# The gate's exponential and the copies of turned weights: their order in ScalarE's program

### Which function is being tuned?

```python
xt = layernorm(x).reshape(-1, 256)          # 4096 tokens
scores = softmax(xt @ gate_w.T)             # over 8 experts
idx = top_k(scores + gate_b, 2)[1]
weights = take_along_axis(scores, idx)
cw = sum(one_hot(idx, 8) * weights[..., None], axis=1)
h1 = einsum('td,efd->etf', xt, w1) + b1[:, None, :]
h3 = einsum('td,efd->etf', xt, w3) + b3[:, None, :]
y = einsum('etf,edf->etd', swiglu(h1 * h3), w2) + b2[:, None, :]
routed = einsum('te,etd->td', cw, y)
out = x + routed + shared_expert(xt)
```

### Which lines change?

In the last batch ScalarE waits for the shifted logits (`g_step` 2) and takes the exponential directly behind `keep_xn`, ahead of the first three weight copies of that batch, instead of between the third and the fourth. Nothing else is changed.

```diff
                 for b in range(B):
                     keep_xn(b)
+                    if b == B - 1:
+                        act.wait_ge(g_step, 2)
+                        nc.scalar.activation(expg, shift, ACT.Exp).then_inc(exp_done, 1)
                     keep_weights(b, range(NXP))
                     if b + 1 < B:
                         norm_sqrt(nc, act, k, mv, sd, mv_done, sd_done, b + 1)
-                    else:
-                        act.wait_ge(g_step, 2)
-                        nc.scalar.activation(expg, shift, ACT.Exp).then_inc(exp_done, 1)
                     keep_weights(b, range(NXP, G))
                     if b + 2 < B:
                         keep_o(b + 2)
                 keep_weights(NE, range(G))
```

### What does the profiler show before the change?

The page is one execution under the profiler, slowest core; times in us unless marked ns, Lnnn a source line. Parts: engine busy times, 40 slices in busy tenths (PEclk is TensorE's granted clock), DMA queues, the critical chain, the costliest instruction groups (busy, mean ns, idle before and its releaser), DMA issues. The chain is left out here.

```text
span 1869.4 us, 39159 instructions
## 1 busy us (share of the span) xinstructions
PE 1683.5 (90%) x10116; PEld 1016.4 (54%) x10117; DVE 1345.8 (72%) x3881; ACT 1032.4 (55%) x2063; POOL 591.6 (32%) x702
## 2 busy tenths in 40 slices
PE   4885899999969979999999999968689999999998
PEld 3543455555546656665565656547545455555554
DVE  3665777777626769999999999824554487877883
ACT  1233466766735659999999999924322122222221
POOL 2011022122216421132213213046267255555541
PEclk8997799999989999999999999989789999999999
DMA  3999455555447762434433432258523233333334
GB/s 126 251 276 252 89 110 108 99 112 101 71 141 232 233 206 79 107 68 104 104 82 89 100 97 62 58 173 284 175 84 92 76 52 56 55 55 56 56 51 124
DMA packets 357199, 221.83 MB, mean 119 GB/s; under 512 B 219189, under 2 KB 332734, under 8 KB 357054
## 3 DMA queue, kind: packets, MB, share of 16 engines
q1 hardware_dynamic: 327302, 152.78, 32.1%
q0 software_dynamic: 28032, 66.61, 15.4%
q10 hardware_dynamic: 1792, 1.57, 0.4%
HBM read 142.82 MB, written 80.81 MB: 120 GB/s over the span
## 5 line engine op out<-in xcount | busy, mean ns | idle before, releaser
L747 DVE CUSTOM_DVE_ANT_0 xa_neg<-xa_sc,kx_bias 128x512 f32<-128x512 f32 x512 | 336.4, 687 | 43.6 <-PE xa_sc L702 35.1
L794 ACT ACTIVATE xa_prob<-xa_neg,xa_nmax 128x512 f32<-128x512 f32 x512 | 352.6, 723 | 11.4 <-DVE xa_nmax L747 8.4
L712 PE MATMUL xa_ptp<-k_ident,xa_prob 128*128 128x128 f32 x2048 | 312.7, 275 | 3.3 <-ACT xa_prob L794 2.0
L712 PEld LDWEIGHTS xa_ptp<-k_ident,xa_prob 128*128 128x128 f32 x2048 | 249.6, 141 | 67.2 <-issue 22.9
L1067 DVE CUSTOM_DVE_ANT_0 sa_neg<-sa_sc,kf_causal 128x128 f32<-128x128 f32 (+3 forms) x512 | 231.9, 489 | 73.3 <-PE sa_sc L989 65.3
L2012 PE MATMUL ff_hp<-xk_w,ff_xgT 128*128 x576 | 259.1, 593 | 0.0
L1102 ACT ACTIVATE sa_pT<-sa_ring 128x512 f32<-128x512 f32 (+3 forms) x512 | 201.0, 444 | 101.4 <-PE sa_ring L1028 92.8
L702 PE MATMUL xa_sc<-hx_ks,hx_qs 96*128 96x512 bf16 x512 | 197.7, 387 | 7.5 <-PEq L80 7.4
L780 ACT COPY xa_pT<-xa_ptp 128x512 f32<-128x512 f32 x320 | 183.3, 573 | 0.0
L989 PE MATMUL sa_sc<-hs_ks,hs_qs 96*128 96x128 bf16 (+3 forms) x512 | 154.4, 314 | 9.3 <-PEq L80 7.4
L2012 PEld LDWEIGHTS ff_hp<-xk_w,ff_xgT 128*128 128x128 f32 x576 | 103.9, 191 | 103.2 <-issue 103.2
(11 more groups left out here) (242 smaller groups left out, 2925.6 us busy)
## 6 DMA issues: line engine op xcount, KB each, us to landing
scratch_qkv<-ps_qkv SPq DMA_DIRECT2D x32, 384.0 KB, 3.0
scratch_parts<-ps_parts POOLq DMA_DIRECT2D x28, 384.0 KB, 3.9
scratch_parts<-pc_parts POOLq DMA_DIRECT2D x28, 384.0 KB, 2.7
ps_src<-scratch_qkv SPq DMA_DIRECT2D x64, 128.0 KB, 4.5
kx_mask<-in_mask_Bx1xSxS_ik_dram SPq DMA_DIRECT2D x8, 1024.0 KB, 7.3
rt_raw<-in_L_ffn_w_dram SPq DMA_DIRECT2D x16, 512.0 KB, 5.2
hx_qs<-scratch_parts SPq DMA_DIRECT2D x32, 192.0 KB, 2.9
hx_qs<-scratch_parts SPq DMA_DIRECT2D x96, 64.0 KB, 2.7
```

The costliest lines, as they stand in the source:

```text
L712: last = nc.tensor.transpose(ptp[:, i % NPT, kt * P:(kt + 1) * P], prob[:, i % NP_, kt * P:(kt + 1) * P], k["ident"][:])
L747: nc.vector.tensor_tensor_reduce(out=neg[:, j % NA], in0=sc[:, bank_of(j)], in1=bias[:, t], scale=-1.0, scalar=HUGE, op0=ALU.add, op1=ALU. ...
L794: nc.scalar.activation(prob[:, j % NP_], neg[:, j % NA], ACT.Exp, bias=nmax[:, j % NM:j % NM + 1], scale=-1.0).then_inc(prob_done, 1)
```

### How long did it take before?

| | us |
|---|---|
| median of 3 runs | 1870.53 (1865.97 to 1879.51) |
| profiled execution, its time | 1870.95 |
| profiled execution, its span | 1869.4 |
| TensorE (PE) busy | 1683.5 (90%) |
| VectorE (DVE) busy | 1345.8 (72%) |
| ScalarE (ACT) busy | 1032.4 (55%) |
| GpSimd (POOL) busy | 591.6 (32%) |
| VectorE's first gate operation (L1667) starts | 1329.58 |
| feed-forward stage's first matmul (L1947) starts | 1364.00 |

### What was predicted before the run?

VectorE's serial routing chain was taken to bound the routing stage. A stage gain of 7.3 to 9.0 us plus perhaps 1 to 2 us by clock, likeliest sum 8.5 us, gave 1862 us, range 1855 to 1868.

### Faster or slower?

Run time stayed within half a per cent, down by 0.32%.

Over 20 executions of each, the kernel went from a median of 1874.44 us to 1868.46 us: a ratio of 0.9968 with a 95% interval of 0.9956 to 0.998, which is 6.0 us, or 3.7 to 8.2 us of 1874.44. The median of before stands 3.9 us above the one from which the forecast started, 1870.53 us, which came from 3 executions.

A forecast was written before the change was run, and what follows sets the result against it.

The forecast's parts named there:

- That VectorE's routing chain ends the stage, and that ScalarE's program order holds it up: Routing stage: VectorE's serial chain sets its end; its sum of exponentials waits 9.55 us for ScalarE, whose weight copies stand first.
- The size of the wait, from one sample, 7.7 to 9.0 us earlier: Last batch's gate: the sum of exponentials starts at 1331.0 to 1332.3 instead of 1340.01 us, 7.7 to 9.0 us earlier.
- The starting level: Whole kernel: the time before the change from which the forecast set out, 1870.53 us, a median of 3 executions.
- The clock of the next stage, 1 to 2 us: Start of the next stage: TensorE's 9.36 us idle ahead nearly closes; a higher granted clock may save 1 to 2 us.
- the forecast's other end of the stage: Routing stage's end: the shared expert's load does not move, ScalarE's last copy ended at 1355.51; stage ends 1353.8 to 1355.5.
- The table load at worst behind the wait, at best inside it: Ahead of the exponential: its 1.28 us table load lies in the wait for the logits or, at worst, follows it.
- The other side, a lower clock from less rest: Last 505 us: with less rest, TensorE is granted about 2% less clock, costing 10 us and ending near 1872 us.

### Why was the prediction wrong?

The forecast was 1862 us, a gain of 8.5 us from 1870.53, in a range of 1855 to 1868. Measured were 1868.46 us and a gain of 6.0 us (3.7 to 8.2) from 1874.44. The 6.5 us between forecast and result have two terms: 3.9 us of starting time and 2.5 us of gain. With the measured gain the same sum would have given about 1864.5 us, and with the measured starting time about 1865.9.

The main cause of the measured gain is the removed wait: VectorE had waited 9.55 us for the exponential in the trace before and waits 0.55 us after, and the rest of the routing stage behind it took the same 24.0 us. With the routing stage run four times in one kernel, the new order took 2263.2 us against 2286.4 with the old, 5.8 us a stage, and the wait was 0.55 us in all four stages against 6.2, 7.0, 8.7 and 6.8 us.

- **That VectorE's routing chain ends the stage, and that ScalarE's program order holds it up: right.** The exponential stood behind three weight copies that waited for TensorE, which waited for a transfer. The Trainium skill, "Trainium Architecture — The Big Picture", section "Inside one NeuronCore", says that each engine has an instruction stream of its own and meets the others only through semaphores. The trace agrees: nothing tied the exponential to that transfer but its place in ScalarE's program, and moving it took the wait from 9.55 to 0.55 us.
- **The size of the wait, from one sample, 7.7 to 9.0 us earlier: too large.** This is the step that failed. The wait is a constant 5.27 us (turning the first group, three copies, table load, exponential) from the moment the weights can be turned, plus the time by which they land behind the logits. That time was 4.28 us in the one profile read, and from -0.14 to 4.17 us in 13 other routing stages (one in the kernel after, and four in each of three kernels that run the stage four times: the old order, the new, and the new with the exponential held until the weights have landed). It is 2.0 us on average over all 14. The 9.55 us was thus the largest of five waits seen with the old order. The average saving by the waits is 6.8 us, an estimate: 2.0 and 5.27 less the 0.55 that stays. The measured times alone would not show the step wrong, as their 3.7 to 8.2 us reach into the forecast; the waits do. With the last expert's load left out, the waits were nearly constant, 3.5 to 4.1 us, which shows that waiting for the transfer makes most of the variation.
- **The starting level: too low.** The forecast set out from a median of 3 executions, 1870.53 us; over 20 the same kernel's median is 1874.44. That is 3.9 of the 6.5 us, more than the error of the gain.
- **The clock of the next stage, 1 to 2 us: did not come.** The forecast was that TensorE's idle time ahead of the feed-forward, 9.36 us, would nearly close. It is 9.37 us after: TensorE's turning of the shared expert stands behind the counting matmuls, and these follow VectorE's selection, so it moved forward with the chain (ScalarE's last copy ended at 1355.51 before and 1353.64 after, though the stage had started 4.47 us later). For the same reason the forecast's other end of the stage, that last copy staying at 1355.51, was no bound: the copy ended 7.3 us ahead of VectorE both times (1355.51 against 1362.82, 1353.64 against 1360.95). Nor do the forecast's terms add up to its 8.5 us as their likeliest sum: 7.3 to 9.0 and 1 to 2 make 8.3 to 11.0.
- **The table load at worst behind the wait, at best inside it: the best case came.** It ran from 1334.60 to 1335.88, ahead of the logits at 1337.57. The Trainium skill, "ScalarE: Activation LUTs", section "What ACT_TABLE_LOAD costs", gives 1283 ns for the load and some 1380 ns of drain, 2.66 us for a switch. The trace agrees with the first, 1.28 us; of a drain it shows nothing: before, the exponential began at 1339.50, 1.31 us behind the end of the copy ahead of it, and the measurement decides.
- **The other side, a lower clock from less rest: did not come.** The granted clock in the feed-forward stage is 0.99 before and after, and its length 505.4 and 506.6 us. Run behind four routing stages it is 505.5 with the old order and 506.2 with the new; some 1 us may be lost there, and whether it is the change's is open.

What the runs leave open is the rest between the 6.8 us by the waits and the 6.0 or 5.8 us by the measured times: it is smaller than the measurement's interval.

### What carries over to other kernels?

An engine runs its program in order, so a short step of a serial chain belongs ahead of bulk copies that wait for a transfer, even if that leaves the engine waiting: here the wait cost ScalarE nothing, as the copies had nothing to copy yet (in the kernel after, the exponential ran from 1337.61 us and the weights were turned from 1338.01). Before pricing such a wait, split it into the part that follows from the program (here 5.27 us, the same to 0.01 us in every stage) and the part that depends on a transfer's landing (here -0.1 to 4.3 us), and don't take the second from a single profile, nor the starting time from three executions when the forecast gain is as small as their spread (here 8.5 us against 13.5). A stage that can be run several times in one kernel gives several samples and multiplies a difference that is near the noise.

### What did the runs show of the hardware that was not expected?

The same load of 1.25 MB, at the same place of the same program, let TensorE start 9.75 us behind its issue in one execution and 6.57 us in another (1324.99 to 1334.74 before, 1331.44 to 1338.01 after). In both, GpSimd issued two stores of 512 KB just behind it. The load's issue and the first of the stores, before and then after:

```profile
1324.99 0.92 SPq L1453 DMA_DIRECT2D rt_raw<-in_L_ffn_w_dram  x2
1325.37 0.80 POOL L1495 DMA_DIRECT2D scratch_x<-rt_x2b  x1 [0.30 <-POOL rt_x2b L1492]
```

```profile
1331.44 0.92 SPq L1453 DMA_DIRECT2D rt_raw<-in_L_ffn_w_dram  x2
1332.80 0.76 POOL L1495 DMA_DIRECT2D scratch_x<-rt_x2b  x1 [0.30 <-POOL rt_x2b L1492]
```

Over the 14 routing stages with the load, the first store was issued 0.2 to 0.4 us behind it in five, and there TensorE could start 9.4 to 9.8 us behind the load's issue; these five are the ones whose weights landed 3.4 to 4.3 us behind the logits. Where the store came 0.8 to 3.1 us behind, it was 6.6 to 8.1 us in eight and 9.5 us in the ninth. No run moved the stores, so it is not shown that they are the cause. The landing also goes against the length of the stage's batches: where L1668 started 103.3 to 106.0 us behind the stage's first load, the weights landed 3.4 to 4.3 us behind the logits in five of six cases (1.5 in the sixth), and where it started 106.3 us or more behind, they landed at most 1.8 us behind, in eight of eight.

The logits' own place varied too, from 5.4 to 8.0 us behind the load's issue. The last batch's sixteen gate matmuls took 1.95 us in eight of the 14 stages, at a granted clock of 1.00 (2.4 GHz), 2.2 to 2.3 us in two, at 0.81 to 0.85, and 3.3 to 3.6 us in four, at a granted clock of 0.50 to 0.57 (1.2 GHz for most of it). TensorE had been idle for the same 1.16 us ahead of them in all 14. In these four the weights landed at most 1.6 us behind the logits. By the gate matmuls' times the slower clock made the logits 1.3 to 1.6 us later there, and so hid that much of the landing (an estimate: 3.25 and 3.58 less 1.95). What decides the clock there was not tried.

The table load ran ahead of the exponential's wait where that was one semaphore (3.0 to 4.6 us ahead of the logits in the five stages with the new order), but behind the logits where a second wait was added, and there it cost 1.3 us in the one stage of four whose weights had landed by then.
